# Reordering the head of a graph layer on one core: first x group ahead of adj, W ahead of e and bias, one group more ahead of the first mix

**Trace summary.** The page is one execution under the profiler, slowest core; times in us unless marked ns, Lnnn a source line. Parts: engine busy times, 40 slices in busy tenths (PEclk is TensorE's granted clock), DMA queues, the critical chain, the costliest instruction groups (busy, mean ns, idle before and its releaser), DMA issues.

```text
span 73.9 us, 1478 instructions
## 1 busy us (share of the span) xinstructions
PE 65.6 (89%) x459; PEld 57.6 (78%) x459; DVE 53.2 (72%) x206; ACT 52.6 (71%) x123; POOL 49.8 (67%) x81
## 2 busy tenths in 40 slices
PE   3998999999999999999999999999999999993000
PEld 1365988989898989898989898989999889992000
DVE  1099989580859594959495959595959779996950
ACT  0607449899077888888888888888884957599730
POOL 5302058099999896969696969696968797562340
PEclk9999999999999999999999999999999999999995
DMA  0989999950000006100700070008000700340744
GB/s 9 288 260 360 342 359 347 351 167 9 0 0 0 0 4 226 63 9 0 257 27 0 0 283 6 9 0 284 0 0 4 279 0 0 119 170 0 274 151 142
DMA packets 9307, 8.87 MB, mean 120 GB/s; under 512 B 466, under 2 KB 9172, under 8 KB 9300
## 3 DMA queue, kind: packets, MB, share of 16 engines
q1 hardware_dynamic: 8880, 8.59, 34.5%
q10 hardware_dynamic: 420, 0.20, 0.9%
HBM read 4.59 MB, written 4.19 MB: 119 GB/s over the span
## 4 chain that ended last, share of the span: by engine, by line
PE 69%; DVE 13%; ACT 8%; DMA 4%; issue 2%; POOL 1%; DVEq 0%; POOLq 0%
PE ps_o L357 23%; PE ps_h L341 18%; PE ps_o L366 15%; PE ps_x L331 9%; ACT xb L271 5%; DMA adj_sb<-in_adj_dram 4%; DVE xb L497 3%; DVE stats L504 3%; ACT std L265 2%; DVE count L442 2%; DVE mv L510 1%; PE ps_o L341 1%; PE ps_o L413 1%; DVE rstd L516 1%; DVE h_lo L434 1%
## 5 line engine op out<-in xcount | busy, mean ns | idle before, releaser
L271 ACT ACTIVATE xb<-xb,shift,rstd 128x128 f32<-128x128 f32 x61 | 25.5, 483 | 3.3 <-POOL shift L223 2.1
L206 POOL TENSOR_TENSOR xb<-xs,bias_sb 128x512 f32<-128x512 f32 x16 | 20.6, 1287 | 3.6 <-issue 3.6
L212 POOL TENSOR_TENSOR xt<-xt,diag_row 128x512 f32<-128x512 f32 x16 | 20.4, 1280 | 2.0 <-ACT diag_row L294 2.0
L497 DVE SCALAR_TENSOR_TENSOR xb<-ps_o,rinv,xb 128x512 f32<-128x512 f32 (+1 forms) x18 | 12.3, 682 | 7.3 <-PE ps_o L366 7.2
L366 PE MATMUL ps_o<-w_diff,xt 128*128 128x128 f32 x128 | 17.2, 275 | 0.0
L366 PEld LDWEIGHTS ps_o<-w_diff,xt 128*128 128x128 f32 x128 | 15.9, 192 | 0.2
L341 PE MATMUL ps_h<-w_sb,xt 128*128 128x128 f32 x120 | 15.8, 275 | 0.0
L341 PEld LDWEIGHTS ps_h<-w_sb,xt 128*128 128x128 f32 x120 | 14.8, 192 | 0.2
L504 DVE BATCH_NORM_STATS2 stats<-xb 128x6 f32<-128x128 f32 x64 | 14.0, 279 | 0.0
L255 ACT ACTIVATE xt<-ps_x 128x512 f32<-128x512 f32 x16 | 9.5, 594 | 5.7 <-PE ps_x L331 5.7
L357 PE MATMUL ps_o<-h_hi,at_hi 128*128 128x512 f32 (+1 forms) x36 | 11.9, 411 | 0.0
(11 more groups left out here) (82 smaller groups left out, 52.4 us busy)
## 6 DMA issues: line engine op xcount, KB each, us to landing
xs<-in_x_dram SPq DMA_DIRECT2D x16, 256.0 KB, 6.0
out_dram<-xb SPq DMA_DIRECT2D x7, 512.0 KB, 2.9
adj_sb<-in_adj_dram SPq DMA_DIRECT2D x1, 256.0 KB, 2.8
out_dram<-xb SPq DMA_DIRECT2D x1, 256.0 KB, 2.1
w_sb<-in_L_gnn_W_dram ACTq DMA_DIRECT2D x1, 128.0 KB, 4.5
out_dram<-xb SPq DMA_DIRECT2D x1, 128.0 KB, 1.9
out_dram<-xb ACTq DMA_DIRECT2D x1, 64.0 KB, 1.9
out_dram<-xb SPq DMA_DIRECT2D x1, 64.0 KB, 1.8
```

The costliest lines, as they stand in the source:

```text
L206: pool.tensor_tensor(xb[:, q, half:half + 2, :, :].rearrange("p b t f -> p (b t) f"), xs[:, g, :, :, :].rearrange("p b t f -> p (b t) f"), ...
L212: pool.tensor_tensor(xt[:, g, :, :, :].rearrange("p b t n -> p b (t n)"), xt[:, g, :, :, :].rearrange("p b t n -> p b (t n)"), diag_row[:, ...
L271: ins = act.activation(xb[:, q, b0 + b, t, :], xb[:, q, b0 + b, t, :], ACT.Identity, bias=shift[:, u, b:b + 1], scale=rstd[:, u, b:b + 1])
L497: dve.scalar_tensor_tensor(xb[:, q, b0:b0 + nb, t, :], mix_bank(u)[:, 0:nb, :], rinv[:, t:t + 1], xb[:, q, b0:b0 + nb, t, :], ALU.mult, AL ...
```

**Starting point.**

| what | value |
|---|---|
| median of 3 runs (lowest to highest) | 76.1 us (75.85 to 76.14) |
| the profiled execution's own time | 75.83 us |
| its span in the profile | 73.9 us |
| busy: TensorE, VectorE, ScalarE, GpSimd | 65.6 (89%), 53.2, 52.6, 49.8 us |
| chain that ended last: TensorE, VectorE, ScalarE, DMA | 69%, 13%, 8%, 4% of the span |
| mean granted TensorE clock | 0.988 of full speed |

**Reference program.**

```
h0 = einsum('bnf,fg->bng', x, W[0]);  h1 = einsum('bnf,fg->bng', x, W[1])
m   = adj > 0
idx = cumsum(m.reshape(-1)) - 1                  # rank of each edge, row by row
A   = where(m, e[0][idx], -9e15);  A = softmax(A, axis=1)
out = einsum('ij,bjg->big', A * I, h0) + einsum('ij,bjg->big', A * (1 - I), h1) + bias
y   = layernorm(x + out, eps=1e-5)               # no gain, no offset
```

**Modification.** The first x group is issued ahead of adj on SyncE's queue, and W ahead of e and bias on ScalarE's. TensorE does two warming matmuls fewer, then the transposes and products of group 0 ahead of the matmul on the row counts, and groups 1 and 2 are transposed ahead of `owner_t`. One group more is transposed and one more multiplied before the first unit, so that the units have one of each less. ScalarE's copies follow that order.

```diff
-        WARM = 9
-        T_HEAD, H_HEAD = 5, 4
+        WARM = 7
+        T_HEAD, H_HEAD = 6, 5
...
         def _(sp):
+            sp.dma_start(xs[:, 0], x_v[0]).then_inc(x_in[0], 16)
             sp.dma_start(adj_sb[:, :], adj.rearrange("(p t) j -> p (t j)", t=T)).then_inc(adj_in, 16)
-            for g in range(NG):
+            for g in range(1, NG):
                 sp.dma_start(xs[:, g], x_v[g]).then_inc(x_in[g], 16)
...
         def _(act):
+            act.dma_start(w_sb[:, :, :], W.rearrange("w f g -> f w g")).then_inc(w_in, 16)
             act.dma_start(e_row[:, :], e[0:1, :]).then_inc(e_in, 16)
             act.dma_start(bias_row[:, :], bias.rearrange("(a f) -> a f", a=1)).then_inc(bias_in, 16)
-            act.dma_start(w_sb[:, :, :], W.rearrange("w f g -> f w g")).then_inc(w_in, 16)
...
+            copy_xt(0)
+            copy_h_hi(0)
             act.wait_ge(params_ps_ok, 3)
             act.activation(e_neg[:, :], ps_e[:, F:F + 2], ACT.Copy, scale=-1.0).then_inc(e_ok, 1)
             act.activation(bias_sb[:, 0, :], ps_e[:, 0:F], ACT.Copy).then_inc(bias_ok, 1)
+            copy_xt(1)
             act.wait_ge(mask_ok, 1)
             act.activation(off_edge[:, :], mask[:, :], ACT.Copy, bias=NEG, scale=-NEG).then_inc(off_edge_ok, 1)
-            copy_xt(0)
-            copy_xt(1)
-            copy_h_hi(0)
             copy_xt(2)
             copy_h_hi(1)
+            copy_xt(3)
+            copy_h_hi(2)
             act.wait_ge(max_ok, 1)
...
-            copy_xt(3)
+            copy_xt(4)
             act.wait_ge(at_ps_ok, 1)
...
-            copy_h_hi(2)
-            copy_xt(4)
             copy_h_hi(3)
+            copy_xt(5)
+            copy_h_hi(4)
...
         def _(pe):
...
+            pe.wait_ge(ident_ok, 1)
+            transposes(0)
+
+            for _ in range(KEEP):
+                pe.matmul(ps_o[0][:, :, :].rearrange("p b f -> p (b f)"), warm[:, 0:P], warm[:, :], start=True, stop=True)
+            pe.wait_ge(w_in, 16)
+            h_products(0)
 
             pe.wait_ge(ones_ok, 1)
-            pe.wait_ge(bias_in, 16)
             pe.wait_ge(e_in, 16)
-            pe.matmul(ps_e[:, 0:F], ones[0:1, :], bias_row[:, :], start=True, stop=True).then_inc(params_ps_ok, 1)
...
             pe.wait_ge(count_ok, 1)
             pe.matmul(ps_a[:, 0:1], before[:, :], count[:, T * N - 1:T * N], start=True, stop=True).then_inc(first_ps_ok, 1)
-            pe.wait_ge(ident_ok, 1)
-            transposes(0)
-
-            for _ in range(KEEP):
-                pe.matmul(ps_o[0][:, :, :].rearrange("p b f -> p (b f)"), warm[:, 0:P], warm[:, :], start=True, stop=True)
+            pe.wait_ge(bias_in, 16)
+            pe.matmul(ps_e[:, 0:F], ones[0:1, :], bias_row[:, :], start=True, stop=True).then_inc(params_ps_ok, 1)
+            transposes(1)
+            transposes(2)
             pe.wait_ge(owner_t_ok, 1)
...
-            transposes(1)
-            pe.wait_ge(w_in, 16)
-            h_products(0)
-            transposes(2)
+            h_products(1)
+            transposes(3)
             pe.wait_ge(owner_ok, 2)
             pe.wait_ge(placed_ok, 1)
             pe.matmul(ps_b[:, :], owner_hi[:, :], placed[:, :], start=True, stop=False)
             pe.matmul(ps_b[:, :], owner_lo[:, :], placed[:, :], start=False, stop=True).then_inc(sparse_ok, 1)
-            h_products(1)
-            transposes(3)
 
             pe.wait_ge(e_ok, 1)
             pe.wait_ge(bias_ok, 1)
             h_products(2)
             transposes(4)
+            transposes(5)
+            h_products(3)
             pe.wait_ge(exp_ok, T)
...
-            h_products(3)
+            h_products(4)
```

**Effect.** The kernel now needs 1.4% more time.

The change makes the kernel slower: 77.08 us median (76.72 to 78.17, seven runs) against 76.13 us beside it; the ratio is 1.0137, with a 95% interval of 1.0097 to 1.0178, or 1.04 us of 76.13.

What follows compares the result with a forecast made beforehand. Bounds: the softmax chain from adj's landing to 12.90 us, then TensorE until about 58 us, then VectorE and ScalarE. Terms: -1.33 + 0.8 + 0.1 + 0.3 = -0.1 us, a draw; predicted 75.9 us, range 75.1 to 76.8.

Steps and rivals of the forecast that it cites:

- Step 1: In the units: one group's transposes (0.44 us) and products (0.89 us) move into TensorE's idle head time, 1.33 us less.
- step 4: Ahead of the exponentials' transposes: group 3's products wait for the first low-part split's buffer, making them 0.3 us late.
- Step 2: At the head's loads: adj, behind 256 KB of x and sharing DMA engines with W, lands 0.8 us later.
- Step 3: At the count's matmul: group 0's products wait for W, landing near 5 us, so TensorE may come 0.1 us late.
- The way to slower that the prediction named: In the head: W and x hold adj back 1.2 us, late W holds the count's matmul 0.4 us more, 76.7 us.

**Why the prediction was wrong.**

A draw was forecast, 75.9 us with a range of 75.1 to 76.8 us and 0.28 for slower; measured were 77.08 us, 0.28 us above that range, a ratio of 1.0137 (1.0097 to 1.0178). The mechanism of the gain and the places of the payments were right; the payments were mis-sized: TensorE came to the count's matmul 0.86 us late instead of 0.1, and adj 1.33 us instead of 0.8. (The forecast's own sum, -0.1 us from 76.1, would have given 76.0 us.)

**The main cause.** The chain from adj to the softmax matrix is pushed back by more than the moved group gives. The exponentials start at 13.73 us instead of 11.75, and the first mix at 17.38 instead of 15.02, 2.36 us later; TensorE's work in the units is 1.33 us shorter and 0.22 us of that is lost in the tail, which leaves 1.25 us. The two traced spans differ by 1.3 us; by the ratio the loss is 1.04 us, since the traced execution of before lies 0.3 us under its median.

Two paths lead to the late mix. One is adj, which lands 1.33 us later behind the first x group. The other is TensorE's own queue, which from the end of the warming matmuls on holds the transposes of group 0, three keeping matmuls on zeros, the products of group 0 and two matmuls on e ahead of the count; it brings the first ranks 0.86 us later still. By the sum at the end of this section adj without TensorE's lateness would have cost 0.4 us (an estimate, 1.26 - 0.86). Undoing one of the two alone brought nothing. With adj issued first again and all else as changed, the kernel took 77.75 us: TensorE then waited for the x behind adj, and the ranks came at 8.90 us. With the new loads alone in the old kernel the ratio was 1.0145 (1.0043 to 1.0247) and the ranks came at 7.13 us instead of 5.90, with VectorE busy up to them, so adj's landing alone makes them late too. The later of the two paths sets the time, so a run that shortens only one of them doesn't give its share.

| kernel | first ranks, us | first mix, us | first mix against before, less 1.33 - 0.22 where the extra group is done ahead of it | traced execution against that of before |
|---|---|---|---|---|
| before | 5.90 | 15.02 | 0 | 0 |
| all of the change | 8.09 | 17.38 | +1.25 us | +1.3 us (span) |
| change, adj issued first | 8.90 | 18.18 | +2.05 us | +1.98 us |
| change, nine warming matmuls | 8.64 | 17.93 | +1.80 us | +1.94 us |
| change, group 0's products behind the count | 7.49 | 17.39 | +1.26 us | +1.28 us |
| change, no extra group | 8.16 | 17.08 | +2.06 us | +1.96 us |
| before, new loads | 7.13 | 16.97 | +1.95 us | +1.84 us |

The fourth column comes from the start of the first mix alone (the tail's 0.22 us taken over from the changed kernel), the fifth from the times of the traced executions (77.81, 77.77, 77.11, 77.79 and 77.67 us against 75.83). They agree within 0.15 us, so where the first mix starts, and how many groups are then done, accounts for the time of every one of these executions.

**Step 1, the gain: 1.33 us less in the units.** Right in TensorE's part, but not all of it reached the end. Without the extra group the kernel took 77.69 us, 0.61 us more, and unit 12's sum came 0.80 us later. The 1.33 us were paid down by the wait under step 4 (0.38 us) and by the tail: with the gain in TensorE's units taken off, the first mix stood at +1.03 us, and unit 12 at +1.25 us, so 0.22 us went where VectorE, ScalarE and GpSimd set the pace and TensorE no longer does.

**Step 2, adj 0.8 us later: measured 1.33 us.** The prediction put adj's delay between two rows, the spacing of the issues (0.55 us) and the time of 256 KB at 290 GB/s (0.9 us), as if one hid the other. They add: adj was issued 0.49 us later, at 1.21 instead of 0.72 us, and `mask` started 3.69 us after that issue instead of 2.85, another 0.84 us, in which 0.26 MB pass at 310 GB/s. (In the five traces with x first, `mask` came 1.13 to 1.33 us later than before.) In the Trainium skill, the page "DMA: Bandwidth & Descriptors", section "Queues, rings and completion order", says that each engine takes up one ring's descriptors in ring order; the trace agrees, with adj 1.33 us later behind one x group and back at 3.57 us once it was first. The same section lets the engines take turns between queues, and the prediction had W take a share. None showed from moving W: `mask` started at 3.57 us with W at the head of the other queue as with W behind e and bias.

**Step 3, TensorE 0.1 us late at the count: measured 0.86 us, on top of adj's 1.33; VectorE stands idle for 0.78 us of it.** This is the step that failed worst. The prediction let group 0's products wait for W at about 5 us and put no price on the rest of the queue. W was there at 4.27 us and held nothing; the products came behind the keeping matmuls, at 6.32 us. Up to there TensorE ran mostly at its lower level: the four transposes took 0.87 us instead of 0.44, the three keeping matmuls 1.11 us. The granted clock in the profile reads 1.00 in these stretches, so only the durations tell it: the transposes took twice as long as later, and three keeping matmuls 1.11 us where they took 0.65 us behind nine warming ones, which fits the 1.2 GHz level against the 2.4 GHz one. Ahead of the rise the engine had done the seven warming matmuls, the four transposes and some of the keeping ones; the eight passes of group 0's products took 0.89 us, as in the steady part. The page "TensorE: Matmul & The Clock Gate" of the Trainium skill (section "What's actually happening") says that the throttled state is the default and that the number of slow matmuls varies from run to run; the traces agree, with nine warming matmuls in 3.47 us before the change and in 4.02 us in two other kernels.

At the rates of the later rows (0.44 and 0.65 us) the transposes and keeping matmuls would have taken 0.89 us less, so the level may be most of this lateness; that is an estimate, and no run isolates it. Two more warming matmuls brought 0.66 us back in these two, cost 0.85 us themselves, and the kernel took 77.79 us. How much stands in the queue counts too. Moving only the products of group 0 behind the count brought the ranks 0.60 us forward and the time nowhere (77.06 us): TensorE then had as much work ahead of the chain's next stop, the matmuls on `placed` (which VectorE makes out of the ranks), and began them at 11.48 us in both kernels.

Of the lateness of the ranks (2.19 us), 0.2 us was won back right after: `owner_t` started 1.99 us later, since `begun`, a VectorE step between the two, took 0.28 us instead of 0.49; in the kernel before, GpSimd's `w_diff` (the difference of the two matrices of W) ran beside it.

**Step 4, the products of group 3 wait for the first split and make the exponentials' transposes 0.3 us late: measured 0.70 us there and 0.38 us at the first mix.** The place was right, and the term in the end nearly so, in part by luck. The split ends at 14.31 us, the products begin 0.14 us behind it and take 1.13 us instead of 0.89, up to 15.58 us, when the exponentials have long been done (the last read-out begins at 14.64 us and takes 0.19 us). So the transposes start 1.85 us behind the start of the exponentials instead of 1.15. From them to the first mix it is then 1.80 us instead of 2.12, which wins 0.32 us back.

**The sum.** Forecast: -1.33 + 0.8 + 0.1 + 0.3 = -0.1 us. Measured in the traces: -1.33 + 1.33 (adj) + 0.86 (TensorE at the count, beyond adj) - 0.2 (`begun`) + 0.38 + 0.22 (tail) = +1.26 us, of the 1.3 us between the two spans. Step 3 makes 0.76 us of the 1.4 us between the two sums, step 2 makes 0.53. The way to slower that the prediction named, adj 1.2 us late and the count's matmul held 0.4 us more, comes nearest; it was priced at 76.7 us, with adj's share near its true size and TensorE's (0.5 with the 0.1 of the sum) at little more than half. But its reasons, W beside x and products held by a late W, are not what the traces show.

What stays open: how much of TensorE's lateness is its lower level and how much the work in its queue, and what the kernel would take with both paths shortened. A kernel without the keeping matmuls ahead of the count was not tried, and neither was one with adj first, group 0 behind the matmuls on `placed` and the extra group elsewhere.

**What to carry to other kernels.**

Work moved into an engine's idle time is free only if it is done before the wait that it fills ends. Here the idle stretch ahead of the count was to be filled with work that could not start before its own load, which stood on the same queue as the load that ends the wait: putting one first delays the other, and an engine that works in program order then makes the chain wait for the filler. Price such a head at the rates of the head, read from its own rows, and add issue and transfer time of a load put ahead instead of choosing between them.

**What the runs showed of the hardware.**

- A VectorE instruction took longer while GpSimd ran one beside it: the count 1.50 us beside `w_diff` (4.00 to 4.46 us) with adj issued first, 1.22 us without in the changed kernel; `begun` 0.49 us beside `w_diff` before the change, 0.28 us after.
- TensorE's pace at the head differs between executions with the same code ahead of it: nine warming matmuls took 3.47 us in the kernel before and 4.02 us in two others, and the granted clock in the records (1.00) doesn't show it.
- One load of 256 KB ahead on the same queue cost the next load 1.33 us (0.49 us of issue and 0.84 us behind it; 1.13 to 1.33 us in five traces), while moving 128 KB to the head of the other queue cost it nothing that the trace shows (3.57 us in both cases).
